# A transformer kernel whose first layer goes through the tokens in two passes over halves

## The chip, the cores and the metric

The kernel is one program on 1 core of a Trainium2 chip. The metric is the device time of one execution in microseconds (us), lower is better. The core has five engines with a queue of instructions each: TensorE (PE, matrix products into the eight PSUM banks), VectorE (DVE), ScalarE (ACT), GpSimd (POOL) and SyncE (SP, which here issues DMA transfers). Each works through its own list in order; between engines only semaphores hold.

## The reference

The input x is 1024 tokens of width 512. Four layers follow, each between two layernorms and added to x:

```python
x = x + _layernorm(_L0_attn_ref(_layernorm(x)), ...)   # retrieval attention from a fixed memory M, z
x = x + _layernorm(_L0_ffn_ref(_layernorm(x)), ...)    # gated feed-forward, ternary weights, 1792 wide
x = x + _layernorm(_L1_attn_ref(_layernorm(x)), ...)   # sliding-window attention, 32 heads, rope
x = x + _layernorm(_L1_ffn_ref(_layernorm(x)), ...)    # dequantized 512 x 512 product
```

The change touches the first of them and its joint with the second. Of the first layer only one query head in four is used, and the same result serves the four:

```python
sig_q = jax.nn.elu(q) + 1.0
q_sel = sig_q[:, :, ::G, :]                       # 8 heads of 128
num = jnp.einsum('bshd,hde->bshe', q_sel, M)
den = jnp.einsum('bshd,hd->bsh', q_sel, z)[..., None] + EPS
out_heads = jnp.repeat(num / den, G, axis=2)
output = out_heads.reshape(b, s, H * D) @ Wo.T
```

## The kernel before

Every fp32 value that goes through TensorE is split into a high part (rounded) and a low part (the rest), and `product` makes three matmuls of a product: high by high, high by low, low by high. So each operand costs a rounding and a subtraction on some engine before TensorE may use it.

**First layer.** The normalized x, transposed, is `xn_hi` and `xn_lo`; both hold all 1024 tokens. For each of 8 heads h: `a_project(h, j)` makes 12 matmuls of 512 columns for token half j; ScalarE takes exp and relu of the bank, VectorE adds them to `sq` (min(exp,1)+relu), ScalarE rounds it to `sq_hi`, VectorE subtracts to `sq_lo`. Four weight blocks of Wo are summed on POOL (`wo_pair`, `wo_sum`), split there (`wos_hi`, `wos_lo`), and multiplied with M on TensorE (`m_times_wo`, 3 matmuls) to `mw_hi`, `mw_lo`. Then for each half 4 small products with z give the denominators (`den_eps`, `rden` on VectorE), and 12 matmuls `sq` by `mw` give four token tiles, which VectorE multiplies by `rden` and adds to `acc` (`acc_tile`, L880). A head is computed for both halves before the next head starts. POOL's `prepare_head(h)` also splits the projection weights (`a_hi`, `a_lo`). Weights have two buffers; SP loads `a_raw` and `wo_raw` of head h when the ones of head h-2 are free. Between heads ScalarE squares the 14 slices of the ternary feed-forward weights (`square`, L661) to check that they are small integers; the sum decides in `inexact` which of two versions of the second layer TensorE runs.

**Joint.** After head 7 the layernorms between the layers run on token pairs (k=1, p): `stats_out`, a power on POOL, `norm_out` (ScalarE), `add_x` (POOL), `stats_in`, a power, `norm_in` (ScalarE), four transposes of a tile on TensorE (`turn(1, t)`), high part, low part. Pairs 0 and 1 (tokens 0 to 511) come ahead of the second layer, pairs 2 and 3 beside its first token half. TensorE reads `inexact` into a register and branches (`TENSOR_LOAD`, `COMPARE_AND_BRANCH`); the version that is run here is the far one.

**Second layer.** 28 units of 16 matmuls (gate, up) and 8 (down), 14 units for each token half. Behind it come the sliding-window attention and the last layer.

The order of the work is written out by hand in each engine's function. Names below: "unit" in the changed kernel is one head for one token half.

Of the kernel before, what the change touches and what calls it, by code (L numbers as in the profile page):

```python
# [12 lines left out]
P = 128  # L13
T = 1024
# [57 lines left out]
L0_FLOATS = 464 + 6 * A_W + 8 * HID + 3 * HID + 8 * HID + KV + KV * P + P + 5 * T + 2 * TILES + 64  # L72
F_AT = L0_FLOATS
QKV_EVEN_AT = F_AT + 6 * F_W
# [3 lines left out]
def build(nc, x_in, a_w, a_wo, a_z, a_bq, f_w, f_scale, down_s, l_qkv, l_wo, d_q, d_zp, d_scale, d_bias,  # L78
          rope, rope_turned, mask, ident_in, out):
    with ExitStack() as ctx:  # L80
# [11 lines left out]
        bq = sb(ctx, "bq", [P, KV])  # L92
        fsc = sb(ctx, "fsc", [P, 2, FT])
# [16 lines left out]

        with ExitStack() as part:
            a_raw = sb(part, "a_raw", [P, 2, A_W])
            a_hi = sb(part, "a_hi", [P, 2, A_W], F32R)
            a_lo = sb(part, "a_lo", [P, 2, A_W], F32R)
            wo_raw = sb(part, "wo_raw", [P, 2, G, HID])
            wo_pair = sb(part, "wo_pair", [P, 2, HID])
            wo_sum = sb(part, "wo_sum", [P, HID])
            wos_hi = sb(part, "wos_hi", [P, 2, HID], F32R)
            wos_lo = sb(part, "wos_lo", [P, 2, HID], F32R)
            mw_hi = sb(part, "mw_hi", [P, 2, HID], F32R)  # L120
            mw_lo = sb(part, "mw_lo", [P, 2, HID], F32R)
            z_col = sb(part, "z_col", [P, KV])
            z_rep = sb(part, "z_rep", [P, KV, P])
            zeros = sb(part, "zeros", [P, P])
            expq = sb(part, "expq", [P, T])
            reluq = sb(part, "reluq", [P, T])
            sq = sb(part, "sq", [P, T])
            sq_hi = sb(part, "sq_hi", [P, T], F32R)
            sq_lo = sb(part, "sq_lo", [P, T], F32R)
            den_eps = sb(part, "den_eps", [P, TILES])  # L130
            rden = sb(part, "rden", [P, TILES])

# [5 lines left out]

        f_full = place("f_full", F_AT, [P, 4, F_W])
        f_hi_at = (F_AT + 4 * F_W, F_AT + 5 * F_W, 0, F_W)
        f_hi = [place(f"f_hi{s}", at, [P, F_W], F32R) for s, at in enumerate(f_hi_at)]
        silu = place("silu", 3072, [P, 2, HALF])
        hid = place("hid", 4096, [P, 2, HALF])
        hid_hi = place("hid_hi", 5120, [P, 2, HALF], F32R)
        hid_lo = place("hid_lo", 6144, [P, 2, HALF], F32R)
        down_row = place("down_row", 7168, [P, HID])

        probs = place("probs", 0, [P, 3 * G * P])  # L150
        pT_hi = place("pT_hi", 1536, [P, 3, G * P], F32R)
        pT_lo = place("pT_lo", 3072, [P, 3, G * P], F32R)
        oT_hi = place("oT_hi", 4608, [P, 2, G * P], F32R)
        oT_lo = place("oT_lo", 6656, [P, 2, G * P], F32R)
        k_rotated = place("k_rotated", 6144, [P, 2, 2, D // 2])
        k_by_sin = place("k_by_sin", 6400, [P, 2, 2, D // 2])
        kT_hi = place("kT_hi", 5632, [P, 2 * P], F32R)
        kT_lo = place("kT_lo", 5888, [P, 2 * P], F32R)
        qkv_odd_hi = place("qkv_odd_hi", 7680, [P, QKV_W], F32R)
        qkv_odd_raw = place("qkv_odd_raw", 7680 + QKV_W, [P, QKV_W])  # L160
        qkv_odd_lo = place("qkv_odd_lo", 7680 + QKV_W, [P, QKV_W], F32R)
        lwo_even_hi = place("lwo_even_hi", 13824, [P, WO_W], F32R)
        lwo_even_raw = place("lwo_even_raw", 13824 + WO_W, [P, WO_W])
        lwo_even_lo = place("lwo_even_lo", 13824 + WO_W, [P, WO_W], F32R)
        cos_sin_T = place("cos_sin_T", 17920, [P, 2, 2 * P])
        bias_row = place("bias_row", 18432, [P, HID])
        q_by_cos = place("q_by_cos", 18944, [P, G // 2 * 2 * P])
        q_by_sin = place("q_by_sin", 19456, [P, G // 2 * 2 * P])
        k_by_cos = place("k_by_cos", 19968, [P, 2, 2, D // 2])
        kT = place("kT", 20224, [P, P])  # L170
        row_max = place("row_max", 20352, [P, 2 * G])
        neg_max = place("neg_max", 20360, [P, 2 * G])
        row_sum = place("row_sum", 20368, [P, 2 * G])
        row_inv = place("row_inv", 20376, [P, 2 * G])
        lwo_odd_hi = place("lwo_odd_hi", F_AT, [P, WO_W], F32R)
        lwo_odd_raw = place("lwo_odd_raw", F_AT + WO_W, [P, WO_W])
        lwo_odd_lo = place("lwo_odd_lo", F_AT + WO_W, [P, WO_W], F32R)
        qT = place("qT", F_AT + 4096, [P, 2, 2, G, P])
        v_hi = place("v_hi", F_AT + 6144, [P, 4, 2, D], F32R)
        v_lo = place("v_lo", F_AT + 7168, [P, 4, 2, D], F32R)  # L180
        q1T_hi = place("q1T_hi", F_AT + 8192, [P, G, P], F32R)
        q1T_lo = place("q1T_lo", F_AT + 8704, [P, G, P], F32R)
        qkv_even_hi = place("qkv_even_hi", QKV_EVEN_AT, [P, QKV_W], F32R)
# [16 lines left out]
        def turn_bank(k, t):  # L200
            if k == 1 and t >= 4 or k == 2 and t < 4:
                return bank[3]
# [119 lines left out]
        def _(sync):  # L322
# [32 lines left out]
            for t in range(4):  # L355
                load_x(t)
# [1197 lines left out]
```

## Time and profile before

| | us |
|---|---|
| median of 3 runs | 1035.75 |
| lowest, highest | 1034.73, 1038.85 |
| the profiled execution | 1034.33 |
| its span in the trace | 1032.5 |
| TensorE busy | 964.9 (93%) |
| VectorE busy | 738.1 (71%) |
| ScalarE busy | 457.8 (44%) |
| POOL busy | 467.1 (45%) |

Times inside the trace count from the start of the span. Matmul durations are modelled and overlap: the distance between two starts is the matmul's cost in a stream, the duration of one is not. Idle time of an engine in a row stands ahead of that instruction.

### The profile page before, as it was taken

To read this page: it belongs to the slowest core of one execution; us is meant where nothing else is said; L and a number is where in the kernel's file an instruction comes from. 1 tells how busy PE (TensorE), PEld (TensorE's weight loads), DVE (VectorE), ACT (ScalarE), POOL (GpSimd) and SP (SyncE) were. 2 spreads that over 40 slices of the span, in tenths; PEclk is the share of its full clock that TensorE was granted. 3 is DMA by queue.
4 is the path that set the end of the run, shared out by engine and by line. 5 is a ranking of instruction groups with operands and counts; after the bars stand their busy time and mean duration, and the time that the engine had idled before them with its cause. 6 is when DMAs were issued, how large, how long until landed. Compare 5 with 4: busy or idle time off the path is not lost.

```text
span 1032.5 us, 16629 instructions
## 1 busy us (share of the span) xinstructions
PE 964.9 (93%) x5882; PEld 853.7 (83%) x5882; DVE 738.1 (71%) x1678; ACT 457.8 (44%) x1075; POOL 467.1 (45%) x627
## 2 busy tenths in 40 slices
PE   5899949999999789999999999999999999999786
PEld 4677737888788778899999999999998999999665
DVE  6767774453563768778878877887887787787666
ACT  5444435565562444433433343343334334333553
POOL 6855352354642444243433434443443443565553
PEclk9999978999999999999999999999999999999999
DMA  9456141544331000102011011011011010011002
GB/s 350 168 203 227 46 171 62 188 178 163 122 123 42 1 1 1 62 1 103 1 42 62 2 41 62 2 42 62 1 42 62 1 42 31 6 57 32 0 1 82
DMA packets 16068, 74.59 MB, mean 72 GB/s; under 512 B 2160, under 2 KB 2544, under 8 KB 12912
## 3 DMA queue, kind: packets, MB, share of 16 engines
q1 hardware_dynamic: 15984, 73.50, 19.3%
q8 instruction: 49, 0.80, 0.3%
q14 instruction: 35, 0.29, 0.1%
HBM read 71.39 MB, written 2.10 MB: 71 GB/s over the span
## 4 chain that ended last, share of the span: by engine, by line
PE 80%; DVE 9%; POOL 4%; issue 4%; ACT 2%; DMA 0%; DVEq 0%; ACTq 0%; POOLq 0%
PE bank L1159 19%; PE bank L1160 19%; PE bank L1161 19%; PE bank L1275 5%; PE bank L1276 5%; PE bank L1371 4%; PE bank L1408 2%; PE bank L1288 2%; PE bank L1289 2%; POOL probs L594 2%; PE bank L1185 1%; DVE stats L806 1%; DVE sq_lo L897 1%; DVE acc L880 1%; DVE q_by_sin L1014 1%
## 5 line engine op out<-in xcount | busy, mean ns | idle before, releaser
L594 POOL TENSOR_SCALAR probs<-probs,row_inv 128x128 f32<-128x128 f32 (+1 forms) x256 | 103.9, 430 | 138.0 <-DVE row_inv L1132 138.0
L541 POOL TENSOR_TENSOR qT<-q_by_cos,q_by_sin 128x512 f32<-128x512 f32 x64 | 82.7, 1291 | 177.2 <-DVE q_by_sin L1014 177.2
L741 ACT ACTIVATE probs<-probs,neg_max 128x128 f32<-128x128 f32 (+1 forms) x256 | 113.6, 445 | 96.1 <-DVE neg_max L1043 96.1
L1009 DVE TENSOR_TENSOR q_by_cos<-bank,cos_sin_T 128x512 f32<-128x512 f32 x64 | 44.2, 691 | 67.6 <-PE bank L1161 63.5
L1275 PE MATMUL bank<-xn_hi,f_hi 128*128 128x512 f32 x224 | 89.9, 401 | 2.6 <-DVE xn_lo L845 1.4
L1014 DVE TENSOR_TENSOR q_by_sin<-bank,cos_sin_T 64x512 f32<-64x512 f32 x128 | 88.1, 688 | 4.0
L1276 PE MATMUL bank<-xn_lo,f_hi 128*128 128x512 f32 x224 | 88.9, 397 | 0.0
L727 ACT ACTIVATE pT_hi<-bank 128x512 fp32r<-128x512 f32 x96 | 57.2, 598 | 64.2 <-PE bank L1371 64.2
L1035 DVE CUSTOM_DVE_ANT_0 probs<-bank,masks 128x128 f32<-128x128 f32 (+1 forms) x256 | 78.0, 350 | 1.5 <-PE bank L1408 0.5
L480 POOL TENSOR_SCALAR f_hi<-f_full 128x1536 fp32r<-128x1536 int32 x28 | 43.0, 1538 | 78.1 <-DMA f_full<-f_w 78.1
L1159 PE MATMUL bank<-xn_hi,qkv_odd_hi 128*128 128x256 f32 x256 | 75.3, 294 | 0.0
L1018 DVE TENSOR_TENSOR pT_lo<-bank,pT_hi 128x512 fp32r<-128x512 f32 x96 | 65.2, 681 | 12.3 <-ACT pT_hi L727 9.2
L1371 PE MATMUL bank<-ident,probs 128*128 128x128 f32 x384 | 59.2, 278 | 15.8 <-POOL probs L594 9.2
L1159 PE MATMUL bank<-xn_hi,qkv_even_hi 128*128 128x256 f32 x256 | 73.9, 289 | 0.0
L1160 PE MATMUL bank<-xn_lo,qkv_odd_hi 128*128 128x256 f32 x256 | 72.5, 283 | 0.0
L1161 PE MATMUL bank<-xn_hi,qkv_odd_lo 128*128 128x256 f32 x256 | 72.4, 283 | 0.0
L733 ACT ACTIVATE oT_hi<-bank 128x512 fp32r<-128x512 f32 x64 | 37.7, 588 | 76.7 <-PE bank L1161 76.6
L1161 PE MATMUL bank<-xn_hi,qkv_even_lo 128*128 128x256 f32 x256 | 71.6, 280 | 0.0
L1160 PE MATMUL bank<-xn_lo,qkv_even_hi 128*128 128x256 f32 x256 | 71.5, 279 | 0.0
L1023 DVE TENSOR_TENSOR oT_lo<-bank,oT_hi 128x512 fp32r<-128x512 f32 x64 | 43.8, 685 | 31.6 <-ACT oT_hi L733 31.4
L1371 PEld LDWEIGHTS bank<-ident,probs 128*128 128x128 f32 x384 | 44.7, 143 | 18.3 <-POOL probs L594 10.3
L752 ACT ACTIVATE kT_hi<-bank 128x256 fp32r<-128x256 f32 x32 | 12.2, 383 | 103.6 <-PE bank L1356 103.6
(167 smaller groups left out, 3159.7 us busy)
## 6 DMA issues: line engine op xcount, KB each, us to landing
f_full<-f_w SPq DMA_DIRECT2D x42, 768.0 KB, 4.2
wo_raw<-a_wo SPq DMA_DIRECT2D x8, 1024.0 KB, 8.5
qkv_even_raw<-l_qkv SPq DMA_DIRECT2D x4, 1536.0 KB, 6.7
qkv_odd_raw<-l_qkv SPq DMA_DIRECT2D x4, 1536.0 KB, 6.8
lwo_even_raw<-l_wo SPq DMA_DIRECT2D x4, 1024.0 KB, 4.9
lwo_odd_raw<-l_wo SPq DMA_DIRECT2D x4, 1024.0 KB, 4.9
a_raw<-a_w SPq DMA_DIRECT2D x8, 320.0 KB, 6.4
x<-x_in SPq DMA_DIRECT2D x8, 256.0 KB, 4.5
```

Of the source, the lines that this page charges most:

```text
L541: nc.gpsimd.tensor_tensor(qT[:, u % 2, :, 2 * j:2 * j + 2, :].rearrange("p t h c -> p h t c"), q_by_cos[:].rearrange("p (h t c) -> p h t c ...
L594: nc.gpsimd.tensor_scalar(probs[:, c], probs[:, c], row_inv[:, j:j + 1], 1.0, ALU.mult, ALU.mult).then_inc(probs_set, 1)
L741: nc.scalar.activation(probs[:, c], probs[:, c], ACT.Exp, bias=neg_max[:, j:j + 1], scale=SCALE, accum_out=row_sum[:, j:j + 1]).then_inc(e ...
L1014: nc.vector.tensor_tensor(by_sin[to], q[source], tab, ALU.mult).then_inc(done, 1)
L1018: nc.vector.tensor_tensor(pT_lo[:, j, :], bank[2 + (j + 1) % 2][:, :], pT_hi[:, j, :].bitcast(F32), ALU.subtract).then_inc(pT_lo_set, 1)
L1035: nc.vector.tensor_tensor_reduce(out=probs[:, c], in0=sbank[:, sc], in1=m, scale=1.0, scalar=LOWEST, op0=ALU.add, op1=ALU.max, accum_out=r ...
L1159: nc.tensor.matmul(o, lhs[0], rhs[0], start=start, stop=False)
L1160: nc.tensor.matmul(o, lhs[0], rhs[1], start=False, stop=False)
L1161: return nc.tensor.matmul(o, lhs[1], rhs[0], start=False, stop=stop)
L1275: nc.tensor.matmul(o, weight, hi, start=k == 0, stop=False)
L1276: last = nc.tensor.matmul(o, weight, lo, start=False, stop=k == KT - 1)
L1371: last = nc.tensor.transpose(bank[2 + (j + 1) % 2][:, h * P:(h + 1) * P], probs[:, o:o + P], ident[:])
```

## The change

The first layer's 8 heads run in 16 units n: units 0 to 7 are heads 0 to 7 for tokens 0 to 511, units 8 to 15 are heads 0 to 7 for tokens 512 to 1023. The split weights of all heads (`a_hi`, `a_lo`, `mw_hi`, `mw_lo`) stay in memory for the second pass. `a_hi` and `wos_hi` are rounded on ScalarE, `a_lo` is subtracted on VectorE; POOL keeps `wo_pair`, `wo_sum` and `wos_lo`, working in `wo_raw`. Loads of `wo_raw` wait for the low part of the head two before; `z` comes as a replicated block by DMA. The checking loads of the feed-forward slices start when the last `m_times_wo` is done, and all 14 squares move into the second pass. The layernorms of token pairs 0 and 1 at the joint move into units 8 to 16 (`NORM_IN_L0`), and `turn(1, t)` of tiles 0 to 3 into units 11 to 14. Memory addresses change for it.

```diff
+TURN_IN_L0 = {1: 4, 2: 5, 3: 6, 4: 7}
+NORM_IN_L0 = {(1, 0): 8, (1, 1): 10}
+SQUARES_AT = {8: 3, 9: 2, 10: 3, 11: 1, 12: 3, 13: 1, 14: 1}
...
             def load_wo(h):
+                if h >= 2:
+                    sync.wait_ge(wos_lo_set, h - 1)
...
-                    sync.wait_ge(squares_set, FT)
+                    sync.wait_ge(squares_set, FT - 3 + q)
...
-                sync.wait_ge(a_lo_set, h - 1)
-                load_a(h)
-                sync.wait_ge(wo_pairs, h - 1)
                 load_wo(h)
-                for f in (2 * h, 2 * h + 1):
-                    if f < FT:
-                        check_slice(f)
+            sync.wait_ge(mw_done, KV)
+            for f in range(FT):
+                check_slice(f)
             for q in range(4):
                 load_slice(q)
+            sync.wait_ge(a_acc, TILES * KV)
             load_qkv(0)
-            sync.wait_ge(a_acc, TILES * KV)
...
+            for h in range(2, KV):
+                wo_pair(h)
+                wo_low(h - 1)
+                wo_sum(h)
+            wo_low(KV - 1)
...
+                act.wait_ge(a_proj, n + 1)
+                if n >= 2:
+                    act.wait_ge(sq_set, n - 1)
+                nc.scalar.activation(expq[:, s, :], bank[s][:, :], ACT.Exp, bias=bq[:, h:h + 1]).then_inc(a_exp, 1)
+                nc.scalar.activation(reluq[:, s, :], bank[s][:, :], ACT.Relu, bias=bq[:, h:h + 1]).then_inc(a_relu, 1)
+                act.wait_ge(sq_set, n + 1)
+                if n >= 2:
+                    act.wait_ge(a_out, 4 * (n - 1))
+                nc.scalar.activation(sq_hi[:, s, :], sq[:, s, :], ACT.Copy).then_inc(sq_hi_set, 1)
+                if n < KV:
+                    mw_high(n)
+                if n + 1 < KV:
+                    wo_high(n + 1)
+                if n + 2 < KV:
+                    a_high(n + 2)
...
+                for f in squares_at(n):
+                    square(f)
...
+            def a_low(h):
+                dve.wait_ge(a_hi_set, h + 1)
+                nc.vector.tensor_tensor(a_lo[:, h, :], a_raw[:, h, :], a_hi[:, h, :].bitcast(F32), ALU.subtract)\
+                    .then_inc(a_lo_set, 1)
...
+                for k, p in l0_norms_at(n, 5):
+                    low_part(k, 2 * p)
+                for k, p in l0_norms_at(n, 6):
+                    low_part(k, 2 * p + 1)
...
+                if n:
+                    denominator(n - 1)
+                if n < HEADS:
+                    elu(n)
+                if n:
+                    acc_tile(n - 1, 0)
+                    acc_tile(n - 1, 1)
+                if n < HEADS:
+                    elu_low(n)
+                if n:
+                    acc_tile(n - 1, 2)
+                    acc_tile(n - 1, 3)
+                if n < KV:
+                    mw_low(n)
+                if n + 2 < KV:
+                    a_low(n + 2)
+                for k, p in l0_norms_at(n, 0):
+                    stats_out(k, p)
...
+                if n >= 2:
+                    pe.wait_ge(den_read, n - 1)
...
+            def head_unit(n):
+                if 1 <= n < HEADS - 1:
+                    a_project(n + 1)
+                denominators(n)
...
+                outputs(n)
+                if n + 1 < KV:
+                    m_times_wo(n + 1)
...
-                for t in range(4):
-                    turn(1, t)
                 pe.wait_ge(xn_lo_set, TILES + 4)
+                pe.wait_ge(a_acc, TILES * KV)
```

Three places show the order. The first is POOL's list in the first layer, where heads 2 and 3 are prepared. Before:

```order
L452 TENSOR_SCALAR a_hi<-a_raw 128x640 [waits a_proj,mw_done,a_loaded1]
L455 TENSOR_TENSOR a_lo<-a_raw,a_hi 128x640 [waits a_hi_set]
L463 TENSOR_TENSOR wo_pair<-wo_raw 128x1024 [waits wo_summed,wo_loaded1]
L468 TENSOR_TENSOR wo_sum<-wo_pair 128x512 [waits wos_lo_set,wo_pairs]
L470 TENSOR_SCALAR wos_hi<-wo_sum 128x512 [waits wo_summed]
L473 TENSOR_TENSOR wos_lo<-wo_sum,wos_hi 128x512 [waits wos_hi_set]
```

The same place now; the sum of 1024 columns, written back into `wo_raw`, is the pair:

```order
L454 TENSOR_TENSOR wo_raw<-wo_raw 128x1024 [waits wo_loaded1]
L465 TENSOR_TENSOR wos_lo<-wo_raw,wos_hi 128x512 [waits mw_done,wos_hi_set]
L459 TENSOR_TENSOR wo_raw<-wo_raw 128x512 [waits wo_pairs]
L454 TENSOR_TENSOR wo_raw<-wo_raw 128x1024 [waits wo_loaded0]
L465 TENSOR_TENSOR wos_lo<-wo_raw,wos_hi 128x512 [waits mw_done,wos_hi_set]
```

POOL has three instructions for a head instead of six: the low part of a head stands behind the pair of the next head, and SP's load of a head waits for the low part two heads before.

The second place is TensorE's end of the first layer. Before:

```order
L1161 MATMUL bank<-mw_hi,sq_lo 128x512
L1255 MATMUL bank<-ones,squares_all 1x1 [waits squares_added,den_read]
L1311 TENSOR_LOAD inexact [waits inexact_set]
L1312 COMPARE_AND_BRANCH
L1185 MATMUL bank<-ident,acc 128x128 [waits a_acc,xn_ready]
L1185 MATMUL bank<-ident,acc 128x128 x3
```

Now (the last output matmuls, then the branch):

```order
L1251 MATMUL bank<-z_rep,sq 128x128 x3
L1272 MATMUL bank<-ones,squares_all 1x1 [waits squares_added]
L1201 MATMUL bank<-mw_hi,sq_hi 128x512 [waits a_acc,mw_lo_set,sq_lo_set]
L1202 MATMUL bank<-mw_lo,sq_hi 128x512
L1203 MATMUL bank<-mw_hi,sq_lo 128x512
...
L1346 TENSOR_LOAD inexact [waits inexact_set]
L1347 COMPARE_AND_BRANCH
L1311 MATMUL bank<-xn_hi,f_full 128x512 [waits f_hi_set,f_full_set,a_acc,xn_lo_set]
```

The transposes are gone from behind the branch; the load of the register and the branch stand directly behind the last output matmuls.

The third place is ScalarE's list in units 10 to 12 of the second pass (before, two squares stood behind the six instructions of a whole head):

```order
L657 ACTIVATE not_read,squares<-f_full 128x1536 [waits squares_set,f_checked1]
L611 ACTIVATE acc<-acc,shift,rstd 128x512 [waits ln_shift]
L611 ACTIVATE acc<-acc,shift,rstd 128x512
L617 ACTIVATE acc<-x,shift,rstd 128x512 [waits ln2_shift]
L617 ACTIVATE acc<-x,shift,rstd 128x512
L677 ACTIVATE expq<-bank,bq 128x512 [waits sq_set,a_proj]
L678 ACTIVATE reluq<-bank,bq 128x512
L682 ACTIVATE sq_hi<-sq 128x512 [waits a_out,sq_set]
```

Norm work and squares of a unit now stand ahead of the next unit's exp, relu and rounding.

## Rows read from the trace of the kernel before

**Rows 1.** The page, chain that ended last, by engine.

```profile
PE 80%; DVE 9%; POOL 4%; issue 4%; ACT 2%; DMA 0%; DVEq 0%; ACTq 0%; POOLq 0%
```

**Rows 2.** Windows: stretch, length, busy time (instructions) of each engine, granted clock, DMA.

```profile
15.57:140.38 124.81, 114.06 (x548) 92.97 (x546) 88.45 (x146) 59.84 (x92) 72.51 (x57) 1.00 0.52 196
140.38:158.37 17.99, 3.92 (x18) 3.14 (x17) 13.20 (x26) 8.44 (x13) 9.88 (x9) 0.61 0.15 46
158.37:1032.50 874.13, 841.35 (x5296) 752.81 (x5296) 626.17 (x1480) 381.02 (x962) 378.26 (x548) 0.99 0.14 51
```

**Rows 3.** Timeline at the joint: start, duration, engine, line, what [idle before].

```profile
140.19 0.19 PE L1255 MATMUL bank<-ones,squares_all 128*1 128x1 f32 x2
145.73 0.14 DVE L940 TENSOR_SCALAR inexact<-bank 1x1 f32<-1x1 f32 x1
149.53 1.52 ACT L617 ACTIVATE acc<-x,shift,rstd 128x512 f32<-128x512 f32 x2 [4.81 <-DVE shift L839]
151.09 1.94 PE L1185 MATMUL bank<-ident,acc 128*128 128x128 f32 x8 [10.70 <-ACT acc L617]
158.37 0.79 PE L1275 MATMUL bank<-xn_hi,f_hi 128*128 128x512 f32 x1 [1.41 <-DVE xn_lo L845]
```

**Rows 4.** DMA queues, stretch 148 to 148.5 us: packets, MB, share.

```profile
q8 instruction: 1, 0.02, 11.4%
```

**Rows 5.** Windows of one microsecond, TensorE's granted clock is the third number from the end.

```profile
145.00:146.00 1.00, 0.00 (x0) 0.00 (x0) 1.00 (x4) 0.00 (x0) 0.00 (x0) 0.50 0.00 0
160.00:161.00 1.00, 1.00 (x4) 0.80 (x3) 0.00 (x0) 0.26 (x1) 0.00 (x0) 0.50 0.00 0
```

**Rows 6.** Chain of waits over two heads: start, duration, what.

```profile
74.16 0.91 PE bank L1223 x8
...
89.12 0.91 PE bank L1223 x8
```

**Rows 7.** Timeline of TensorE in one head.

```profile
73.31 0.40 PE L1159 MATMUL bank<-wos_hi,a_hi 128*128 128x512 f32 x1
74.00 1.06 PE L1223 MATMUL bank<-z_rep,sq 128*128 128x128 f32 x8
```

**Rows 8.** Lines, 0 to 158 us: count, busy us, mean ns, idle before.

```profile
L880 DVE SCALAR_TENSOR_TENSOR acc<-bank,rden,acc 128x512 f32<-128x512 f32 x56 | 38.7, 741 | 0.4
L463 POOL TENSOR_TENSOR wo_pair<-wo_raw 128x1024 f32<-128x1024 f32 x8 | 21.3, 2660 | 0.0
L661 ACT ACTIVATE not_read<-f_full 128x1536 f32<-128x1536 int32 x14 | 20.7, 1480 | 0.6
L473 POOL TENSOR_TENSOR wos_lo<-wo_sum,wos_hi 128x512 fp32r<-128x512 f32 x8 | 10.3, 1294 | 0.7
```

**Rows 9.** Page and tile view: landing time of loads of 1024 KB.

```profile
lwo_even_raw<-l_wo SPq DMA_DIRECT2D x4, 1024.0 KB, 4.9
DMA to landing us min/median/max: 7.4/8.5/11.7
```

**Rows 10.** Timeline, start-up and head 0: POOL and VectorE.

```profile
14.62 2.37 POOL L463 TENSOR_TENSOR wo_pair<-wo_raw 128x1024 f32<-128x1024 f32 x1
26.31 2.34 POOL L463 TENSOR_TENSOR wo_pair<-wo_raw 128x1024 f32<-128x1024 f32 x1
27.09 2.10 DVE L891 SCALAR_TENSOR_TENSOR sq<-expq,reluq 128x512 f32<-128x512 f32 x1
```

**Rows 11.** Timeline, one half of head 3: ScalarE and VectorE.

```profile
85.67 0.69 ACT L647 ACTIVATE expq<-bank,bq 128x512 f32<-128x512 f32 x1 [4.47 <-PE bank L1161]
86.25 0.68 ACT L648 ACTIVATE reluq<-bank,bq 128x512 f32<-128x512 f32 x1
86.97 0.69 DVE L891 SCALAR_TENSOR_TENSOR sq<-expq,reluq 128x512 f32<-128x512 f32 x1 [2.30 <-ACT reluq L648]
87.69 0.63 ACT L655 ACTIVATE sq_hi<-sq 128x512 fp32r<-128x512 f32 x1 [0.76 <-DVE sq L891]
88.36 0.69 DVE L897 TENSOR_TENSOR sq_lo<-sq,sq_hi 128x512 fp32r<-128x512 f32 x1 [0.70 <-ACT sq_hi L655]
```

More of the change, by code:

```diff
@@ L69, in norms_at, with l0_norms_at, squares_at @@
     return [kp for kp, first in NORM_IN_FFN.items() if first + step == i]
[L72 to L74 removed]
+HEADS = 2 * KV
+TURN_IN_L0 = {1: 4, 2: 5, 3: 6, 4: 7}
+NORM_IN_L0 = {(1, 0): 8, (1, 1): 10}
+SQUARES_AT = {8: 3, 9: 2, 10: 3, 11: 1, 12: 3, 13: 1, 14: 1}
+def l0_norms_at(n, step):
+    return [kp for kp, first in NORM_IN_L0.items() if first + step == n]
+def squares_at(n):
+    done = sum(count for m, count in SQUARES_AT.items() if m < n)
+    return range(done, done + SQUARES_AT.get(n, 0))
+QKV_EVEN_AT = 29608
 REGION = QKV_EVEN_AT + 2 * QKV_W
@@ L150, in build @@
[L150 to L158, printed above, removed]
@@ L680, in _ @@
+            a_high(0)
+            norm_in(0, 0)
+            norm_in(0, 1)
+            for t in range(4):
+                high_part(0, t)
+            a_high(1)
+            wo_high(0)
+            act.wait_ge(early_consts_in, 16 * 2)
+            for n in range(HEADS + 1):
+                head_unit(n)
             act.wait_ge(late_consts_in, 16 * 3)
@@ L1251, in _, with denominators @@
-            for h in range(2, KV):
-                head(h)
-            pe.wait_ge(den_read, 2 * KV)
-            pe.wait_ge(squares_added, 1)
-            nc.tensor.matmul(bank[0][0:1, 0:1], squares_all[:], ones[:], start=True, stop=True)\
-                .then_inc(squares_summed, 1)
+            def denominators(n):
+                pe.wait_ge(sq_set, n + 1)
+                for i in range(4):
+                    o = i * DEN_STEP
+                    last = nc.tensor.matmul(bank[n % 2][:, o:o + P], sq[:, n % 2, i * P:(i + 1) * P], z_rep[:, n % KV, :],
+                                            start=True, stop=True)
+                last.then_inc(den_done, 1)
@@ new lines, in outputs @@
+            def outputs(n):
+                h, s = n % KV, n % 2
+                pe.wait_ge(sq_lo_set, n + 1)
+                pe.wait_ge(mw_lo_set, h + 1)
+                for i in range(4):
+                    if n:
+                        pe.wait_ge(a_acc, 4 * (n - 1) + i + 1)
+                    c = slice(i * P, (i + 1) * P)
+                    product(bank[4 + i][:, :], (sq_hi[:, s, c], sq_lo[:, s, c]), (mw_hi[:, h, :], mw_lo[:, h, :]),
+                            True, True).then_inc(a_out, 1)
```

523 lines of the change are left out of this document (233 added, 290 removed).

## The prediction

> **What bounds the kernel now.** Read the chain of waits first: four fifths of it is TensorE, so only what shortens TensorE's work or fills its holes counts [rows 1]. Then cut the span into stages. The second layer and all behind it, 874 us, keep TensorE busy for 841 and are not touched [rows 2]. The first layer proper, 124.8 us, has it busy for 114. Between the two lies the one large hole: 18.0 us with 3.9 busy, at a mean clock of 0.61 [rows 2]. The timeline shows why: after the last matmul at 140.2 the layernorms of tokens 0 to 511 run link by link, TensorE makes 8 transposes at 151.09, and the feed-forward starts at 158.37 [rows 3]. So the change can win at most these 18 us and the holes inside the heads. A head takes 14.96 us, from one start of the denominators to the same one of the next head [rows 6]. Its work is 51 matmuls of 512 columns and two groups of denominators. Three matmuls take 0.69 us [rows 7], so 0.233 each and 11.9 for 51; a denominator group is 0.9 [rows 6]; together 13.7, so 1.3 us of a head is waiting.
>
> **What the change leaves of TensorE's work.** The count of matmuls is the same. A unit is 12 matmuls to project the next unit (2.8), 0.9 of denominators, 12 output matmuls (2.8): 6.5 us; in the first pass m_times_wo adds 0.7. If nothing waited, a first pass would take 7.2 per unit.
>
> **First pass: the loop of the Wo buffers.** I find a loop that is longer than 7.2. SP loads wo_raw of head h+2 only when POOL has finished the low part of head h. A load of 1024 KB takes 4.9 us when little else is moving [rows 9]; then POOL adds the pair, and only behind it, in its order, comes the low part of head h+1, which frees the buffer for the next load. The pair costs 2.34 us undisturbed and 2.66 in the mean [rows 8, 10], I take 2.7; the low part is 1.3 [rows 8]; hand-overs I estimate at 0.2. Period: 4.9 + 2.7 + 1.3 + 0.2 = 9.1 us. The sum fits into the load's time. TensorE waits for the low part at the end of each unit, so the first pass goes at 9.1, not 7.2. The bounds: with 2.34 for the pair 8.7; with the shortest landing that a Wo load had in this stage, 7.4, when transfers ran side by side [rows 9], 11.6. I take 9.1 because only these loads are under way after the first 23 us, which is the state of the row with 4.9.
>
> The start: before, POOL began the first pair at 14.62 [rows 10]. In the new queue the same bytes stand ahead of that load, and POOL no longer splits projection weights; I estimate 13.5. Pair 2.4, sum 1.3 (same size as the low part), a power for the layernorm 0.7, second pair 2.4, low part of head 0 1.3, small hand-overs: 21.7. The projections of units 0 and 1 are done by about then. The next load queues behind six projection weight loads, so 5.3 instead of 4.9: low part of head 1 at 21.7 + 5.3 + 2.7 + 1.3 = 31.0. Five periods on, head 6 is at 76.5. Then m_times_wo 0.7, unit 6 with the last m_times_wo 7.2 (head 7's low part needs no load in between, and comes in time), unit 7 6.5: the first pass ends at 90.9.
>
> **VectorE and ScalarE in the first pass.** VectorE has per unit four accumulations of 0.74, sq and sq_lo of 0.69, mw_lo of about 0.7, a_lo of 640 columns, about 0.85, and 0.3 of small ones: 6.2 [rows 8, 11]. Sq, sq_lo and a_lo read both operands from SBUF, and such an instruction took 2.10 instead of 0.69 when a pair was running on POOL [rows 10, 11]. Two of three stretched by 1 give 8.2, still under 9.1; the loop covers it. If the loop were shorter, VectorE would be late next. The Trainium skill, page SBUF — State Buffer, section SBUF: two separate sides, says that VectorE and GpSimd share a pair of ports under a lock and the loser blocks for the whole instruction. The trace agrees in kind with 2.10. By a strict lock all three would be stretched, 9.2 per unit, and the pass would end within 1 us of the same time.
>
> **Second pass.** TensorE's bare work is 7 x 6.5 + 3.7 = 49.2, and four transposes of tiles at 0.45 (an estimate: half of the 0.97 that a tile took at half clock [rows 3]): 51.0. ScalarE: from the start of exp to the end of the rounding of sq a unit holds it 2.65 [rows 11], 8 units 21.2; all 14 squares 20.7 [rows 8]; two norm_out and two norm_in of 1.5 each [rows 3] 6.1; four high parts of about 0.6, 2.5. Sum 50.5, as much as TensorE, and lumped: units 10 to 13 carry eight squares beside three of the four norm pairs. In addition `a_project(n+1)` now waits until VectorE has read the denominators of unit n-1, and VectorE does that after the statistics and low parts of the layernorms, some of which wait for POOL's powers or for ScalarE. Laying units 8 to 15 of the four engines beside each other, I get stalls of 0.2 in unit 10, 3.8 in unit 11 (behind shift_out and the late exp), 0.2 in unit 12, 2.7 in unit 13 (behind low_part, whose high part stands behind three squares): 7. The bounds are 0 (all slips into slack) and about 12 (every norm step once on the path). I take 7. The last output matmul then ends at 90.9 + 51.0 + 7.0 = 148.9.
>
> **The joint.** Everything of the layernorms of tokens 0 to 511 is then done but the last low part, and the last accumulation is 1 us late. But the register load and the branch now stand directly behind the last matmul. Before, `inexact` was written at 145.87, and the transposes began only at 151.09, though the norm that they wait for had its first tile at 150.34 (149.53 and half of 1.52, less the overlap) [rows 3]. A packet of the instruction queue moved at 148 [rows 4]. So load, branch and what it fetches take up to 5.2 us, and this lay beside the norms; now it is bare. Bounds 1.0 and 5.2; I take 4.7. The Trainium skill, page Runtime: NRT & Kernel Launch, section Instruction fetch mechanics, says that a taken branch out of the prefetched window forces a fetch of the target; by it the pause stays, without it the feed-forward would start 3.7 us earlier.
>
> The feed-forward starts at 153.6 instead of 158.37. The clock is no gain: it had fallen to 0.50 after a pause of 5 us and was still there at 160 [rows 5], and the new pause is as long; should it stay high, 1.4 us (seven matmuls at 0.2 less) come on top. POOL's third weight slice now waits for down_row, which stands in SP's queue behind a load of 1536 KB issued after the last accumulation; about 8 us, against about 9 that TensorE works on slices 0 and 1 (40 matmuls at 0.233), so hidden, with 1 us to spare.
>
> **Sum.** The profiled execution took 1034.33, of which 158.37 lie ahead of the feed-forward. 153.6 + 876.0 = 1029.6. The median of the runs shown is 1.4 above the profiled one, so the measured median may lie somewhat above the sum; I forecast 1030. About 0.5%, 5.2 us, is what a measurement can tell from no change.
>
> **Rivals.** (1) The second pass fits: squares and norms slip into slack, no stall. 7 us less: 1022.6. For it speaks that ScalarE works one unit ahead; against it the demand of 50.5 in 51. Chance 0.2. (2) TensorE is the bound in both passes: period 7.2, first pass ending near 78, no stalls: 1034.3 less 25, 1009. It needs Wo loads of 3 us, and no row has one. Chance 0.05. (3) VectorE takes more in the second pass: stalls of 12, 1034.6, no change. The low parts and statistics of the joint all go through it. Chance 0.17. (4) Slower: the Wo load is as slow as in the old first layer. At 7.4 the period is 11.6, six periods give 15 us more: 1044.6. It decides from a period of 9.9, where the 4.8 us of gain are used up. For it speaks that every row of this very load has at least 7.4; against it that these ran beside slices of 768 KB. Chance 0.08, and 0.5 is left to the forecast.
>
> **How the numbers follow.** The likeliest case by itself spans 1026 to 1034 (pair 2.34 or 2.84, stalls 4 to 10, branch 3 to 5.2). Its half of the chance splits into 0.28 under 1030.6 and 0.22 above; with rivals 1 and 2, faster is 0.53. Same: 0.22, most of rival 3 (0.13) and the part of rival 4 that ends short of 1040.9 (0.03): 0.38. Slower: 0.04 and 0.05, 0.09. The range takes in rival 1 and 3: 1021 to 1038.
>
> **What would show it.** Right: Wo loads of about 4.9 in the first pass, each pair waiting for its DMA, low parts 9.1 us apart; TensorE idle about 2 us ahead of each m_times_wo; stalls on VectorE's denominator reads or on sq_lo in units 11 and 13; a hole of 4 to 6 us behind the last output matmul; behind it the stage of 874 us as before. Wrong: low parts 7.2 apart (rival 2) or over 9.9 apart (rival 4), or a feed-forward that waits at its third slice.

## The result, and the profile after

The changed kernel took 1028.8 us (median of 4 runs, 1027.31 to 1032.36), the kernel before 1036.49 (4 runs, 1034.73 to 1038.85). The ratio is 0.9928 with the interval [0.9902, 0.9954]: faster by 0.7%. Six more runs of the same code gave 1029.74 and a ratio of 0.9927 [0.9905, 0.9948]. The profiled execution below was the longest of the four: 1032.36, with a span of 1030.6. Its parts are compared with the parts of the profiled execution of before (1034.33), which lies below all four timed runs of before. So these two traces differ by 2.0 us where the medians differ by 7.7, and what follows accounts for 2.5 us. A second trace of the old order (`before_no_branch` below) starts its feed-forward 2.3 us later than the first; where the rest of the difference lies, no trace here shows.

The windows of the stages come first. Columns are those of [rows 2]: busy time and instructions of TensorE, its weight loads, VectorE, ScalarE and GpSimd, then the granted clock. The last three stand against the three of before.

```profile
20.00:84.00 64.00, 52.39 (x239) 41.33 (x238) 49.88 (x68) 28.87 (x49) 36.17 (x22) 0.95 0.32 109
94.70:155.91 61.21, 54.18 (x265) 43.62 (x263) 44.50 (x95) 43.99 (x63) 10.84 (x10) 0.97 0.56 203
15.57:153.29 137.72, 121.31 (x568) 97.37 (x568) 104.39 (x183) 79.12 (x120) 51.43 (x35) 0.96 0.47 167
153.29:155.91 2.62, 0.39 (x3) 0.04 (x1) 1.26 (x2) 0.00 (x0) 0.00 (x0) 1.00 0.29 58
155.91:1030.60 874.69, 841.95 (x5296) 755.83 (x5296) 627.13 (x1480) 381.05 (x960) 381.72 (x550) 0.99 0.15 53
```

The hole of 17.99 us has shrunk to 2.62, and the first layer has grown from 124.8 to 137.7: it took in the layernorms and the transposes, and it waits for the Wo buffers as shown below (the squares were in it before, too). The feed-forward starts at 155.91 instead of 158.37, and what follows takes 874.7 against 874.1. So 12.9 of the 15.4 us that the hole lost were paid back inside the two passes. The chain that ended last says where; its first line [rows 1] gave TensorE 80% and no DMA share:

```profile
PE 74%; DVE 8%; POOL 8%; issue 5%; ACT 3%; DMA 1%; SPq 0%; ACTq 0%; DVEq 0%; POOLq 0%
```

GpSimd's share has doubled. Its timeline in the first pass (start, duration, operation, idle time before it) shows the loop of the Wo buffers:

```profile
29.08 1.72 POOL L465 TENSOR_TENSOR wos_lo<-wo_raw,wos_hi 128x512 fp32r<-128x512 f32 x1
30.76 1.29 POOL L459 TENSOR_TENSOR wo_raw<-wo_raw 128x512 f32<-128x512 f32 x1
35.79 2.38 POOL L454 TENSOR_TENSOR wo_raw<-wo_raw 128x1024 f32<-128x1024 f32 x1 [3.75 <-DMA wo_raw<-a_wo]
38.12 1.76 POOL L465 TENSOR_TENSOR wos_lo<-wo_raw,wos_hi 128x512 fp32r<-128x512 f32 x1
39.84 1.29 POOL L459 TENSOR_TENSOR wo_raw<-wo_raw 128x512 f32<-128x512 f32 x1
46.17 2.39 POOL L454 TENSOR_TENSOR wo_raw<-wo_raw 128x1024 f32<-128x1024 f32 x1 [5.05 <-DMA wo_raw<-a_wo]
48.51 1.73 POOL L465 TENSOR_TENSOR wos_lo<-wo_raw,wos_hi 128x512 fp32r<-128x512 f32 x1
...
57.61 1.73 POOL L465 TENSOR_TENSOR wos_lo<-wo_raw,wos_hi 128x512 fp32r<-128x512 f32 x1
```

Low part to low part is 9.0, 10.4 and 9.1 us. Every pair waits for its DMA. The waits of this stretch say the same in sums (total, times, longest), first GpSimd's, then TensorE's:

```profile
POOL wo_raw L454 <- DMA wo_raw<-a_wo: 25.2, 6, 5.3
```

```profile
PE bank L1201 <- POOL wos_lo L465: 9.7, 5, 2.7
```

The view of the Wo tile gives the landing times from 20 to 84 us, where [rows 9] had 7.4 to 11.7:

```profile
DMA to landing us min/median/max: 4.8/5.2/6.4
```

Two of the six loads were slow, 6.2 and 6.4 us, the others took 4.8 to 5.5. Beside each of the two a packet of the instruction queue moved (at 42 and 71 us), beside the others none of that queue (q8). The same two were slow in all four traces of this order (6.1 to 6.4). That the packet is the cause is not shown: in `low_first` one moved near the end of a load that landed in 4.7.

In the second pass the view marks four waits of TensorE, and one at the branch:

```profile
115.77 0.47 PE L1201 MATMUL bank<-xn_hi,a_hi 128*128 128x512 f32 x1 [0.78 <-DVE den_eps L919]
119.78 1.16 PE L1251 MATMUL bank<-z_rep,sq 128*128 128x128 f32 x8 [0.95 <-DVE sq L903]
121.70 0.50 PE L1201 MATMUL bank<-mw_hi,sq_hi 128*128 128x512 f32 x1 [0.76 <-DVE sq_lo L911]
133.79 0.63 PE L1220 MATMUL bank<-ident,acc 128*128 128x128 f32 x4 [2.15 <-DVE xn_lo L869]
...
151.71 0.12 DVE L959 TENSOR_SCALAR inexact<-bank 1x1 f32<-1x1 f32 x1
153.29 0.39 PE L1203 MATMUL bank<-mw_hi,sq_lo 128*128 128x512 f32 x1
155.91 0.47 PE L1311 MATMUL bank<-xn_hi,f_hi 128*128 128x512 f32 x1 [2.23 <-issue]
```

`inexact` is written before the last matmul, and the last accumulation, for which TensorE also waits, ends at 154.56. So nothing that the profile names holds TensorE at 155.91 ("issue"): it is the register load and the branch. The load itself ran at 151.9, beside the last output matmuls (tile view of `inexact`):

```profile
L1346 PEldq TENSOR_LOAD <-inexact x1: 491/491/491, 151.9 to 151.9; - x1
```

Between 153 and 154 us a packet of the instruction queue moves again, as in [rows 4]:

```profile
q8 instruction: 1, 0.02, 5.9%
```

### The profile page after: what moved, and what is told of

The parts are those of the page before. It is cut to its first block, busy times and chain, and to the rows that moved or that the text cites. A ratio compares the mean times of both kernels' runs of the same rounds, so it can differ in the third digit from the quotient of the medians.

```text
span 1030.6 us, 16645 instructions
## 1 busy us (share of the span) xinstructions
PE 968.2 (94%) x5882; PEld 857.3 (83%) x5882; DVE 742.3 (72%) x1686; ACT 467.8 (45%) x1091; POOL 437.7 (42%) x594
## 4 chain that ended last, share of the span: by engine, by line
PE 74%; DVE 8%; POOL 8%; issue 5%; ACT 3%; DMA 1%; SPq 0%; ACTq 0%; DVEq 0%; POOLq 0%
PE bank L1201 18%; PE bank L1203 17%; PE bank L1202 17%; PE bank L1311 5%; PE bank L1312 5%; PE bank L1406 4%; PE bank L1443 2%; PE bank L1324 2%; PE bank L1325 2%; POOL wo_raw L454 2%; POOL probs L594 2%; DMA wo_raw<-a_wo 1%; DVE stats L830 1%; POOL wos_lo L465 1%; PE bank L1220 1%
## 5 line engine op out<-in xcount | busy, mean ns | idle before, releaser
L472 POOL TENSOR_SCALAR f_hi<-f_full 128x1536 fp32r<-128x1536 int32 x28 | 43.0, 1536 | 96.0 <-DMA f_full<-f_w 72.0
L1406 PEld LDWEIGHTS bank<-ident,probs 128*128 128x128 f32 x384 | 45.7, 145 | 18.0 <-POOL probs L594 10.4
```

Of the source, the lines that this page charges most:

```text
L1406: last = nc.tensor.transpose(bank[2 + (j + 1) % 2][:, h * P:(h + 1) * P], probs[:, o:o + P], ident[:])
```

## The experiments

**again** is the changed kernel once more, beside `low_first` on one chip.

> The changed kernel once more, as the yardstick of this group. Both theories: 1027 to 1032 us, median near 1029, since the first pass waits for eight loads in a row whose landing times differ from execution to execution.

Measured: 1029.74 (6 runs), 0.9927 [0.9905, 0.9948]. The feed-forward started at 155.89 in its trace, against 155.91. The result (0.9928) is repeated. The expectation's reason isn't borne out: the loop has six loads, and the same two were slow as in the first trace.

**low_first** takes the loop apart: the low part of a head no longer stands behind the pair of the next.

```diff
             for h in range(2, KV):
+                wo_low(h - 1)
                 wo_pair(h)
-                wo_low(h - 1)
                 wo_sum(h)
```

> POOL makes the low part of head h-1 ahead of the pair of head h instead of behind it; nothing else moves. Theory: the first pass is set by the loop load, pair, low part, load. With the low part first a buffer is free about 2.5 us after the product of the head before, the loop shrinks to 5.6 us per head, and TensorE's 7.2 us per unit or VectorE's 8.2 take over: the low parts of Wo stand 7.2 to 8.2 us apart instead of 9.0 to 10.5, six of them, the pauses ahead of the products that let the clock fall are gone (1.7 us), together 9 to 15 us less: 1014 to 1020. Rival: VectorE with a_lo added to it is what sets the first pass, and POOL's low part only shows as the last to come; then low parts stay over 9 us apart and the time within 2 us of the changed kernel.

Measured: 1020.67 (5 runs), 0.9835 [0.9813, 0.9856], 9.1 us below `again` from the same chip, 0.7 above the range that was expected. GpSimd's timeline, and the window of one unit:

```profile
39.77 1.33 POOL L465 TENSOR_TENSOR wos_lo<-wo_raw,wos_hi 128x512 fp32r<-128x512 f32 x1 [2.30 <-ACT wos_hi L647]
41.06 2.38 POOL L454 TENSOR_TENSOR wo_raw<-wo_raw 128x1024 f32<-128x1024 f32 x1
43.52 1.75 POOL L459 TENSOR_TENSOR wo_raw<-wo_raw 128x512 f32<-128x512 f32 x1
47.58 1.33 POOL L465 TENSOR_TENSOR wos_lo<-wo_raw,wos_hi 128x512 fp32r<-128x512 f32 x1 [2.30 <-ACT wos_hi L647]
```

```profile
47.80:55.60 7.80, 7.80 (x41) 6.43 (x40) 7.76 (x12) 4.01 (x8) 5.42 (x4) 1.00 0.41 135
```

The period is 7.8, the waits for the DMA are gone, and the feed-forward starts at 144.28, 11.6 earlier. So the loop was what set the first pass. TensorE's waits in the second pass are those of the changed kernel. Now TensorE and VectorE are both busy through the whole unit; the loop covered both before.

**low_first_pool_alo** moves `a_lo` from VectorE to the idle part of GpSimd, to see whether VectorE alone sets the 7.8.

```diff
                 wo_low(h - 1)
+                a_low_pool(h)
                 wo_pair(h)
...
-                if n + 2 < KV:
-                    a_low(n + 2)
```

> As low_first, and the low parts of the projection weights of heads 2 to 7 are subtracted on POOL, as before the change. In low_first a unit of the first pass takes 7.8 us, with VectorE busy for 7.76 and POOL for 5.4. Theory: VectorE with a_lo on it has become the bound of the first pass; moved, VectorE falls to about 7.0 and the unit to 7.2 to 7.4: six units, 2.5 to 3.5 us less than low_first, 1017 to 1018.5. Rival: TensorE's own small pauses make the 7.8, or POOL, now at 7, holds the port longer: no gain or a loss of up to 3.

Measured: 1021.23 (5 runs), 0.9848 [0.9828, 0.9869], no gain over `low_first`. Two units of its trace as a window, and from its timeline a row each of GpSimd and VectorE:

```profile
47.69:62.95 15.26, 15.26 (x79) 12.83 (x78) 15.18 (x22) 8.27 (x15) 13.61 (x9) 1.00 0.38 139
```

```profile
50.47 2.40 POOL L454 TENSOR_TENSOR wo_raw<-wo_raw 128x1024 f32<-128x1024 f32 x1
...
50.51 2.91 DVE L910 SCALAR_TENSOR_TENSOR sq<-expq,reluq 128x512 f32<-128x512 f32 x1
```

VectorE has an instruction less (0.8 us of work) and is busy for 15.18 of 15.26 us all the same. Its `sq`, 0.69 alone [rows 11], takes 2.91 beside a pair of 2.40. In `low_first` it was `a_lo` that met the pair, and took 2.34. What was taken off VectorE comes back as time that it spends blocked; the unit went from 7.80 to 7.63, not to the expected 7.2 to 7.4. Whether the last 7.6 are TensorE's or VectorE's, the run doesn't tell: both stay full. TensorE's 7.2 of the prediction left out a transpose of a tile in four of the units (0.35 each).

**short_squares** reads only 8 columns of each slice instead of 1536 (the check of the weights is left out in all but name), so that ScalarE has 20 us less work in the second pass.

```diff
-                nc.scalar.activation(not_read[:], f_full[:, (f + 2) % 4, :].bitcast(I32), ACT.Square,
+                nc.scalar.activation(not_read[:, 0:8], f_full[:, (f + 2) % 4, 0:8].bitcast(I32), ACT.Square,
```

> The 14 squares read and write 8 columns of a slice instead of 1536 (the check of the rest of the weights is left out; loads, waits and counts stay). Theory: ScalarE, filled by squares and norms in lumps, causes the stalls of units 11 to 13; 14 instructions of 1.48 shrink to about 0.2, the stalls on sq, sq_lo and xn_lo go, what stays is the wait for the denominators behind POOL's powers (about 1): 4 to 6 us less, 1023 to 1025. Rival: VectorE's own load in the second pass causes them (statistics, low parts of the joint); then the time stays within 1.5 us.

Measured: 1031.07 (6 runs), 0.9931 [0.9910, 0.9952], no difference from the changed kernel: the expected 4 to 6 us did not come. TensorE's waits behind 84 us in its trace:

```profile
PE bank L1251 <- DVE sq L903: 1.0, 1, 1.0
PE bank L1201 <- DVE den_eps L919: 0.8, 1, 0.8
PE bank L1201 <- DVE sq_lo L911: 0.8, 1, 0.8
PE bank L1220 <- DVE xn_lo L869: 0.2, 1, 0.2
```

Only the wait for `xn_lo` goes, from 2.15 to 0.2, and with it the half clock behind it (1.00 throughout); its feed-forward starts at 152.56. So in the trace the squares are worth some 3 us, which the times don't show. The other three waits, all in unit 11, stay with ScalarE idle for 4.22 us ahead of them. They come from the order: the denominators behind `shift`, which waits for GpSimd's power, and exp behind norm_out and norm_in, which hold ScalarE from 114.82 to 117.75. The expectation's rival, VectorE's load, isn't shown by the equal times. An exp ahead of the norms was not tried.

**no_branch** and **before_no_branch** call the version for small integers directly (they leave out the choice between the two versions, here without effect on what is computed), in the changed kernel and in the one before.

```diff
-            low = pe.value_load(inexact[0:1, 0:1].bitcast(I32))
-            with pe.If(low != 0):
-                second_layer(False)
-            with pe.Else():
-                second_layer(True)
+            second_layer(True)
```

> TensorE runs the exact version of the second layer without reading the register and without the branch; the other version is left out. Theory: the pause of 2.4 us behind the last output matmul is the bare cost of load, branch and fetch; without it about 1.0 is left for the last accumulation, 1.0 to 1.5 us less. Rival: the pause is the last accumulation and its semaphore alone, and nothing changes; or the fetch costs the 4.7 of the prediction in executions other than the profiled one, and 3 to 4 us go.

> The kernel before, without register load and branch (the other version of the second layer is left out). Theory: there the branch lay beside the layernorms; only the 0.7 us by which the transposes started after their norm (151.09 against 150.4) go: within 1.5 us of the kernel before. Rival: branch and fetch slow TensorE down beyond their own place, and 2 us or more go. Its trace is also a second look at the attention of the old layout, which took 711.0 us from its first projection in the one trace of before and 712.5 to 713.4 in the five of changed kernels: if the new memory layout costs that, it stays at 711; if it is spread between executions, it can be 712 or more.

Measured: before without branch 1036.23 (10 runs), 0.9999 [0.9978, 1.0019]: the branch was hidden there, as the prediction had it. In its trace the transposes waited 10.07 instead of 10.70 us, and the next ones 2.60 instead of 1.96, so from the last matmul to the feed-forward it stayed at 18.2. The attention behind it took 710.5 us, in the other trace of the old layout 711.0, and in the eleven of the new layout 709.5 to 715.1: a cost of the new addresses isn't shown, though most of the eleven lie above. The changed kernel without it: 1030.55 (6 runs), 0.9929 [0.9906, 0.9953], unresolved against 1029.74. Its trace has the feed-forward at 153.40, and these waits around it:

```profile
PE bank L1311 <- DVE acc L933: 1.1, 1, 1.1
PE bank L1311 <- POOL f_hi L472: 0.6, 1, 0.6
```

The last accumulation is late by 1.1, as predicted, and 0.6 come back at the third slice: its cover is used up (GpSimd starts it at 161.98 instead of 163.00, 1.0 earlier, while TensorE is 2.5 earlier: the cover was 2.5 − 0.6 − 1.0 = 0.9 us). So the bare branch is seen in the trace (a wait of 2.2 to 4.9 us over eight traces, of which 1.1 would be left without it), and its worth in the time is not shown.

**low_first_second** reorders the second pass of `low_first`: VectorE takes the denominators first and the statistics and low parts of the joint's layernorms behind the accumulations, and the squares are spread.

```diff
-SQUARES_AT = {8: 3, 9: 2, 10: 3, 11: 1, 12: 3, 13: 1, 14: 1}
+SQUARES_AT = {8: 3, 9: 3, 10: 2, 11: 1, 12: 1, 13: 2, 14: 2}
...
+                if n:
+                    denominator(n - 1)
                 for k, p in l0_norms_at(n, 1):
                     shift_out(k, p)
-                for k, p in l0_norms_at(n, 2):
-                    stats_in(k, p)
                 for k, p in l0_norms_at(n, 3):
                     shift_in(k, p)
-                for k, p in l0_norms_at(n, 5):
-                    low_part(k, 2 * p)
-                for k, p in l0_norms_at(n, 6):
-                    low_part(k, 2 * p + 1)
...
                     acc_tile(n - 1, 3)
+                for k, p in l0_norms_at(n, 2):
+                    stats_in(k, p)
+                for k, p in l0_norms_at(n, 5):
+                    low_part(k, 2 * p)
+                for k, p in l0_norms_at(n, 6):
+                    low_part(k, 2 * p + 1)
```

> As low_first, with the second pass put in another order: VectorE reads the denominators before it waits for the powers, the statistics and low parts of the joint come behind the accumulations of a unit, and the squares are 3, 3, 2, 1, 1, 2, 2 in units 8 to 14. Theory: what stalls the second pass is order, a wait for another engine ahead of what TensorE needs; the rows of low_first show 1.6 + 2.2 + 0.8 + 0.8 us of it in units 11 to 13: 3 to 5 us less than low_first, 1016 to 1018. Rival: VectorE and ScalarE are simply full there, and the stalls move to other units: within 1.5 us of low_first.

Measured: 1036.31 (12 runs), 0.9992 [0.9977, 1.0006], 15.6 us slower than `low_first` (on another chip; the ratios say 1.6% too): the expected gain failed. TensorE's waits behind 84 us:

```profile
PE bank L1220 <- DVE xn_lo L869: 10.9, 3, 5.6
PE bank L1251 <- DVE sq L903: 2.6, 1, 2.6
PE bank L1201 <- DVE den_eps L919: 1.7, 1, 1.7
PE bank L1311 <- DVE xn_lo L869: 1.5, 1, 1.5
PE bank L1201 <- DVE sq_lo L911: 0.6, 1, 0.6
```

The longest of them in the timeline, with VectorE's instruction that it waits for, and the window of the pass:

```profile
129.55 0.68 DVE L869 TENSOR_TENSOR xn_lo<-bank,xn_hi 128x512 fp32r<-128x512 f32 x1
130.38 1.08 PE L1220 MATMUL bank<-ident,acc 128*128 128x128 f32 x4 [5.61 <-DVE xn_lo L869]
```

```profile
84.00:159.11 75.11, 57.66 (x258) 46.44 (x256) 44.01 (x93) 43.07 (x61) 10.79 (x10) 0.89 0.44 156
```

The transposes of a tile wait until VectorE has read the tile before out of the shared bank. They stand in TensorE's list, which goes in order; with the low part at the end of VectorE's unit, TensorE stands still until then. The waits sum to 17.3 against 7.0 in `low_first`, and TensorE's busy time over the same work is 57.66 against 53.23 us, at a mean clock of 0.89 against 0.97: 10.3 and 4.4 make 14.7 of the 14.8 by which the feed-forward is later.

**all_three** adds to this `a_lo` on GpSimd and the qkv load of 1536 KB behind the three small loads.

```diff
             sync.wait_ge(a_acc, TILES * KV)
-            load_qkv(0)
...
             sync.dma_start(bias_row[:], d_bias).then_inc(bias_in, 16)
+            load_qkv(0)
```

> low_first, a_lo on POOL, the second pass in the new order, and the load of the first attention weights put behind the three small ones that the second layer waits for. Theory: the gains add up, and the feed-forward, started earlier, does not wait for its third slice (0.6 us in no_branch): 1013 to 1016. Rival: they overlap, since each of them only uncovers the next wait: 1017 to 1019.

Measured: 1035.83 (12 runs), 0.9994 [0.9976, 1.0011], with the same waits (10.6 us for `xn_lo`): the expected 1013 to 1016 failed. The stall swallows what the rest might give.

**low_first_den**, **low_first_den_squares** and **low_first_den_squares_qkv** take the suspects of that failure one by one: only the denominators first; then the spread squares as well; then the qkv load. The statistics and low parts stay where they were.

```diff
+                if n:
+                    denominator(n - 1)
                 for k, p in l0_norms_at(n, 1):
                     shift_out(k, p)
...
-                if n:
-                    denominator(n - 1)
                 if n < HEADS:
                     elu(n)
```

> As low_first, and of the reordering of low_first_second only one part: VectorE takes the denominators of unit n-1 ahead of shift_out, stats_in, shift_in and the low parts; these stay ahead of sq, in their old order. Theory A (low_first_second lost its 15 us because the low parts of the joint stood behind the accumulations, while turn(1, t) waits for them in TensorE's list): here the low parts are where they were, so nothing is lost; TensorE's wait of 0.8 us for den_eps goes, the one of 2.2 for xn_lo stays; time 1020 to 1021, the same as low_first (1020.7). Rival B (taking the denominators first was what cost the 15 us, since it moves the norm chain behind TensorE's bank): 1030 or more, with waits of 5 us and more for xn_lo.

> As low_first_den, and the squares of the second pass dealt as 3, 3, 2, 1, 1, 2, 2 over units 8 to 14 instead of 3, 2, 3, 1, 3, 1, 1. In low_first TensorE waits 4.8 us in the second pass: 0.8 den_eps, 1.0 sq, 0.8 sq_lo, 2.2 xn_lo. Theory A: the 2.2 for xn_lo stand behind a high part behind three squares of unit 12, and 0.8 are VectorE's order; both go, about 3 of 4.8; 1018, faster than low_first by 2 to 3 us. Rival B: the waits are passed on to sq and sq_lo of the next unit, as short_squares left three of its four: 1020 to 1021. Rival C (spread squares were the reason for the 15 us of low_first_second): 1030 or more.

> As low_first_den_squares, and SP issues the qkv load of 1536 KB behind the three small loads, down_row among them, instead of ahead. The third slice of the feed-forward on GpSimd waits for down_row; in the other kernels that is hidden by about 1 us. Theory A: hidden there, so moving it changes nothing: same as low_first_den_squares within 1 us. Rival B (the wait is at the edge, and the joint is now shorter): 1 to 3 us faster. With low_first_second and all_three, both at 1036, this pair also tells that the queue order was not the cause there.

Measured: 1021.85 (5 runs), 0.9849 [0.9833, 0.9866]; 1022.24 (4 runs), 0.9863 [0.9846, 0.9879]; 1022.74 (5 runs), 0.9868 [0.9847, 0.9889]. None loses the 15 us. What is left as their cause is the only part not among them: the statistics and low parts behind the accumulations, which fits the 5.61 us for `xn_lo`; neither of the two was moved alone. None gains over `low_first` either. TensorE's waits of the second of them:

```profile
PE bank L1311 <- issue: 4.9, 1, 4.9
PE bank L1251 <- DVE sq L903: 2.6, 1, 2.6
PE bank L1201 <- DVE sq_lo L911: 1.4, 2, 0.8
PE bank L1220 <- DVE xn_lo L869: 0.6, 1, 0.6
```

The wait for `den_eps` is gone and the one for `xn_lo` down from 2.2 to 0.6, but the one for `sq` has grown from 1.0 to 2.6. Most of this is the work of the denominators alone, not of the spread squares: `low_first_den` has no wait for `den_eps`, 0.7 for `xn_lo` (its expectation had 2.2 staying) and 2.3 for `sq`. The wait moves to the next link, as rival B has it. With the qkv load last, GpSimd begins the third slice at 146.22 instead of 151.66, and the time does not move: it is hidden. So `low_first`, with one line moved, has the lowest median, 1.6% below the kernel before; its interval overlaps those of `low_first_pool_alo` and of these three.

## Why the prediction was right, step by step

The forecast was 1030.0, measured 1028.8. That the two numbers meet within 1.2 us is in part luck. The sum was built on an execution of before of 1034.33, 2.2 below the median of 1036.49. It had the feed-forward 4.8 us earlier, the trace has 2.5, and the medians have a gain of 7.7, of which no trace shows more. In the profiled execution the sum of 1029.6 stands against 1032.36. The mechanisms can be checked there. The terms:

**The loop of the first pass** was the right mechanism, and the one that the experiments show most firmly. Predicted 9.1, measured 9.6 in the mean over heads 1 to 6 (30.8 to 78.8 us), near the 9.9 at which the gain would have been gone. Three periods were 9.0 to 9.1. The terms shared the sum otherwise than written: the pair ran undisturbed at 2.39 instead of 2.7, while the low part took 1.72 instead of 1.3; the loads landed in 5.2, not 4.9. Two loads that took longer (GpSimd idle 5.05 and 5.3 instead of 3.7 us) made periods of 10.4 and 10.5. Head 6 thus came at 78.8 instead of 76.5.

**The end of the first pass** was missed by 3.8 us: 94.7 instead of 90.9. The first 2.3 are the late loads. The other 1.5 are the clock, which the prediction had not priced in this stage (last section). Head 0 was ready at 21.1, predicted 21.7.

**VectorE** was hidden in the first pass: 7.8 us busy per unit of 9.6 in the mean from 37.10 to 85.13, within the predicted 6.2 to 8.2, but 8.88 of 9.08 in the fullest one. Its sum had left out the `xn_lo` of tiles that are turned in this pass (0.68 each). "If the loop were shorter, VectorE would be late next" is half shown by `low_first`: VectorE is busy for 7.76 of 7.80, but TensorE is, too. The rule of the Trainium skill (page SBUF — State Buffer, section SBUF: two separate sides), that the loser of the shared ports blocks for the whole instruction, is borne out by the 2.91 for `sq` beside a pair of 2.40. The loser is whichever of the two engines comes second. In the changed kernel GpSimd's low part at 38.12, which meets `sq`, takes 1.76 instead of 1.29, and VectorE's `sq_lo` at 39.96, which meets GpSimd's sum at 39.84, takes 1.71 instead of 0.69:

```profile
37.51 1.21 DVE L903 SCALAR_TENSOR_TENSOR sq<-expq,reluq 128x512 f32<-128x512 f32 x1
...
39.96 1.71 DVE L911 TENSOR_TENSOR sq_lo<-sq,sq_hi 128x512 fp32r<-128x512 f32 x1
```

**The second pass** took 58.8 us (94.7 to 153.5) against 58.0, with two errors that nearly cancel. The marked waits sum to 4.6, but the view counts them from modelled ends. Counted between starts (0.23 for a matmul, 0.81 for a denominator group), the four are 0.9, 1.1, 1.1 and 2.3 us. Two short ones, not marked, come to them: 0.3 in unit 9, where the outputs start at 105.20 and `sq_lo` ends at 105.15, and 0.25 in unit 10, where the projection starts at 108.30 and `den_eps` ends at 108.15. So the stalls were 0.25, 3.2, 0 and 2.3 in units 10 to 13, where the prediction had 0.2, 3.8, 0.2 and 2.7; with unit 9 that is 6.0 instead of 7.0, on the links that it named. What it left out is the half clock behind the wait at 133.79, 1.5 us. The bare work is then 51.3 against 51.0.

**The joint.** The branch came bare, as predicted, but at 2.4 us between starts (2.2 marked) instead of 4.7; the clock stayed at 1.00, where the prediction had counted on half. So the term was oversized. The 5.2 between `inexact` and the transposes [rows 3] was not a misreading of the branch: from `inexact` to the feed-forward the changed kernel takes 4.1 us. What the prediction left out is an overlap: `inexact` is written 1.7 us ahead of the last matmul's end, and load and branch begin beside these matmuls. In `again`, the same code, 5.7 us pass from `inexact`, the marked wait is 3.8, and the clock falls to half behind it; there the term is nearly as predicted. The Trainium skill (page Runtime: NRT & Kernel Launch, section Instruction fetch mechanics) has the taken branch fetch its target; the packet at 153 us and the pause agree. The three stages make +3.8 + 0.8 − 2.3 = 2.3 us late: the feed-forward starts at 155.9 instead of 153.6.

**What follows** was said to stay at its 874 us: 874.7 here. Over the eleven profiled executions with the new order it was 872.3 to 878.6 us, and 874.1 and 875.2 in the two of the old, so a single trace can't show a difference of 2 us here. The third slice came behind `down_row` and was hidden, with 0.9 us to spare, predicted 1.

The rivals: (1) had no stalls in the second pass and (3) had 12 us; 6.0 lies between, and the forecast's 7 nearer than either. (2) falls with the period of 9.6; but with the one line of `low_first` the first pass comes down to 7.8 per unit without a Wo load of 3 us, so "It needs Wo loads of 3 us" held for the written order only. (4) falls with landings of 5.2, though the period of 9.6 was near the 9.9 from which it decides. Of the signs named at the end of the prediction one failed: the hole behind the last output matmul was 2.4 us, not 4 to 6. The others were seen, with low parts 9.6 apart in the mean; TensorE's waits ahead of `m_times_wo` were 1.1 to 2.7 us where "about 2" stood, and one of the six was missing.

## What to carry to other kernels

Where a buffer is released by an instruction that stands behind the wait for the next load of the other buffer, two buffers work as one: look for the order of release and wait in one engine's list before adding buffers or moving work to other engines. Here one line was worth as much as the rest of the change (9.1 us against 8.2 on the same chip). When several waits of 1 us are in reach of one another, on an engine as full as TensorE is here, removing one can pass it on to the next; a wait at a branch shrinks by the work that is queued between the value it reads and the branch; and an instruction may go to the end of a list only when no one waits for it in order.

## What the runs showed of the hardware

The granted clock fell after short pauses, though not after each. Windows of the changed kernel behind pauses of 2.11 us (ended at 30.85) and 2.71 us (ended at 78.89):

```profile
32.00:33.00 1.00, 1.00 (x4) 0.81 (x3) 1.00 (x2) 1.00 (x3) 0.04 (x1) 0.50 0.62 180
80.00:81.00 1.00, 1.00 (x4) 0.71 (x4) 0.45 (x1) 1.00 (x2) 0.07 (x1) 0.50 0.00 0
```

Before, a longer pause left it at full speed:

```profile
29.95 0.47 PE L1159 MATMUL bank<-mw_hi,sq_hi 128*128 128x512 f32 x1 [3.18 <-DVE mw_lo L868]
...
31.00:32.00 1.00, 1.00 (x6) 0.82 (x5) 1.00 (x2) 0.91 (x3) 0.92 (x2) 1.00 0.00 0
```

Nor did it fall after the 2.50 us that ended at 50.29 in the changed kernel. After a fall, 8 matmuls of 512 columns took 3.4 us instead of 1.9, so each cost 1.5 us: the one at 31 us was covered by the loop, the ones at 79 and 134 were paid. At the branch the clock stayed at 1.00 behind marked waits of 2.23, 2.24, 2.50 and 2.56 us, and was at 0.50 behind 2.91, 3.51, 3.82 and 4.86. The 3.82 is that of `again`, whose stretch from the feed-forward to the attention took 165.3 us instead of 162.1:

```profile
157.00:158.00 1.00, 1.00 (x4) 0.81 (x3) 0.00 (x0) 0.00 (x0) 0.00 (x0) 0.50 1.02 426
```

But 2.11 us brought the fall elsewhere and 3.18 did not, so the length of the pause alone doesn't decide. What does was not settled; pauses of 2 us in a full TensorE should be priced with it as possible.

At a register load and taken branch TensorE stood for 2.2 (twice), 2.5, 2.6, 2.9, 3.5, 3.8 and 4.9 us, in eight traces of kernels that end the first layer with the same instructions. Part of this spread is where the count begins. From the end of the instruction that writes `inexact` to the first matmul behind the branch it is 4.1 to 4.4 us in six of the eight, and 5.7 in the other two (`again`, `low_first_den_squares`); what differs besides is how much matmul work is still queued behind that write, 0.7 to 1.7 us. Why two took 5.7 stays open.
